# Shifted position scores loaded from SyncE's queue, full-size causal transposes, a row-sum spreading in four narrow pieces, and weight roundings moved later

## The chip, the cores and the metric

The kernel runs on all eight cores of one Trainium2 chip. Each core computes the rows of every sequence whose position is congruent to its own number modulo eight, so that causal work is spread evenly; no core waits for another. The metric is the device time of the slowest core in microseconds.

## The reference, cut to what matters

Two decoder layers work on x of shape (4, 512, 256), with 16 heads of 16:

```
x += tanh(g0)*xattn0(norm(x), ctx)   # scores = (q+rw)k + shift((q+rr)pos); causal; softmax; @v; @Wo
x += tanh(h0)*moe0(norm(x))          # 8 experts, top 2, linear: x @ Wi[e] @ Wo[e]
x += tanh(g1)*xattn1(norm(x), ctx)   # scores = qk - mask*10000; softmax; @v; @Wo
x += tanh(h1)*ffn1(norm(x))          # norm, attention across the batch, norm, 8 experts, top 2, gelu
```

In the first layer `_rel_shift` moves each query's position scores by an amount that depends on the query, and keys later than the query are masked.

## The kernel before, in words

A core holds 256 tokens (4 sequences of 64 queries) in two tiles of 128. A *unit* is one sequence, one pair of heads: 64 queries times 2 heads make the 128 rows of a score tile, 512 keys its columns. Each layer has 32 units; four units are a *group*, and eight units share one sequence.

The whole order of work is one list, written by `schedule` and `attend`. Every engine walks the same list and acts on the steps that concern it, so each engine's queue holds its work in the order of the list, and engines meet on semaphores. For a unit the steps are `scores` (three products of rounded parts on TensorE, L717, then VectorE adds the second term and finds the row's extreme, L1265), `exponentials` (ScalarE, L1044, with the row sum), `turn_p` (four transposes on TensorE, L794, copied out of the bank by ScalarE, L932), and per group `weigh` (16 products of values and turned probabilities, L810, and the spreading of inverse row sums to the output's layout, L813), `inverse` and `gather` on VectorE.

Between them lie fillers: `keys` (L766) and `values` (L779) of the next sequence, `fold` (L787), the product of the two matrices of an expert of the first layer, and `mix` (L845). The keys of the second layer (first of them at list step 154) need that layer's wk, which ScalarE rounds (L1022) and VectorE subtracts (L631); ScalarE's queue then holds the rounding of wv before it can drain those keys' banks.

*The shift.* `relative` computes a unit's position scores, ScalarE or VectorE copies them to `rel` (L942), and SyncE writes them to a scratch tensor in DRAM (L592) in rows whose pitch makes the shift. Two units form one row set r (16 in all). The step `skewed` reads them back, two DMAs for each r (L674): it waits for the write to land, for the filler values (`negs`) for r below 8, and from r = 4 on for the units that used the same buffer before. In the kernel before, these reads are issued from GpSimd's queue, which also holds `norm` (its power) and `split_context` (L681). SyncE's queue holds all other loads and the writes. In the list, the read of r = 6 and 7 stands just before `load_weights` (11 loads, among them four experts), the read of r = 8 and 9 between the loads of the second layer's wk and wv, and the read of r = 10 and 11 after the last four units' writes.

*The causal transposes.* `turned_tiles` says that of a unit's four 128-column blocks of probabilities the last two have rows only from 64 and from 96 on in the causal layer; `turn_p` transposed only these rows.

*The last stage.* The second layer's feed-forward takes eight experts for tile 0, then for tile 1. For each, `hidden` (L882), a transpose `turn_h` (L888) and `experts` (L903) run on TensorE. A product in full float32 is two passes; one *in parts* is three products of rounded operands (`float32r`) and needs the step `split` of its expert: ScalarE rounds w1 and w2 (L1092, L1093), VectorE subtracts (L1374, L1378), in place, so that for an expert that tile 0 takes in full the subtraction waits for tile 0's products. `SPLITS` and `SPLIT_AFTER` say which expert is split after which of the 18 iterations. Beside tile 0's experts runs tile 1's second block (norms, the attention across the batch, routing), placed by `SECOND_TILE`.

Of the kernel before, what the change touches and what calls it, by code (L numbers as in the profile page):

```python
# [18 lines left out]
P = 128  # L19
CORES = 8  # L20
B, L, D = 4, 512, 256
H, DH = 16, 16
# [122 lines left out]
FIRST_TILE = [0, 1, 3, 5, 7, 8, 9, 12, 13, 14, 15]  # L145
SECOND_TILE = [0, 0, 1, 2, 2, 3, 5, 5, 5, 6, 6, 6]

# [3 lines left out]
KEY_SETS = 4  # L151
FIRST_IN_PARTS = 4

SPLITS = list(range(FIRST_IN_PARTS, E)) + list(range(FIRST_IN_PARTS))
SPLIT_AFTER = [0, 1, 1, 2, 4, 5, 5, 7]

# [114 lines left out]
def program(nc, io, out):  # L271
# [5 lines left out]
    with stack:  # L277
# [244 lines left out]
        def _(sp):  # L522
# [26 lines left out]
            for step in STEPS:  # L549
# [32 lines left out]
                elif kind == "relative" and step[1] % ROWS == ROWS - 1:  # L582
# [6 lines left out]
                    for t in range(SPANS):  # L589

                        span, start = P // SPANS, L - SPAN * (t + 1)
                        sp.dma_start(shifted_rows(r % DRAM_SETS, start, L - start, t * QL // SPANS, QL // SPANS),  # L592
                                     rel[r % SETS][span * t:span * (t + 1), :, start:L]).then_inc(rel_written[r % SETS], 16)
                elif kind == "load_late":

# [38 lines left out]
        def _(pool):  # L634
# [11 lines left out]
            for step in STEPS:  # L646
                kind = step[0]
                if kind == "norm":
# [6 lines left out]
                    if j == 0:  # L655
                        pool.wait_ge(normed, TT)
                        for i in range(SETS):
                            for t in range(SPANS - 1):
                                rows = slice(t * P // SPANS, (t + 1) * P // SPANS)
                                pool.memset(skew[i][rows, :, SPAN * (t + 1):L], NEG).then_inc(skew_set, 1)  # L660
                        pool.wait_ge(skew_set, SETS * (SPANS - 1))
                elif kind == "skewed":

                    r = step[1]
                    if r % SETS == 0 and r < DRAM_SETS:
                        pool.wait_ge(negs_written[r // SETS], 16 * SETS)
                    pool.wait_ge(rel_written[r % SETS], 16 * SPANS * (r // SETS + 1))
                    if r >= SETS:
                        wait_drained(pool, ("scores", ROWS * (r - SETS) + ROWS - 1))
                    for t in range(SPANS):  # L670
                        span, first = P // SPANS, t * P // SPANS
                        rows = bass.AP(rel_rows[r % DRAM_SETS].tensor, rel_rows[r % DRAM_SETS].offset + first * ROWS * REL_ROW + LAST,
                                       [[ROWS * REL_ROW, span], [REL_ROW, ROWS], [1, SPAN * (t + 1)]])
                        pool.dma_start(skew[r % SETS][first:first + span, :, 0:SPAN * (t + 1)], rows).then_inc(skew_loaded[r % SETS], 16)  # L674
                elif kind == "split_weights" and step[1] == 0:
# [8 lines left out]
        def _(pe):  # L684
# [4 lines left out]
            for step in STEPS:  # L689
# [99 lines left out]
                elif kind == "turn_p":  # L789
                    u = step[1]  # L790
                    wait_exponentials(pe, u)
                    wait_free(pe, step)
                    for k, (first, at, size) in enumerate(TURNED[u // (B * SLOTS)]):
                        mm = pe.transpose(to[:, at:at + size], probs[u % 6][first:P, k * P:(k + 1) * P],  # L794
                                          const[first:P, C_IDENT + first:C_IDENT + P])
                elif kind == "weigh":
# [9 lines left out]
                    for k, (first, start, size) in enumerate(TURNED[n // B]):  # L806
                        for p in range(PAIRS):
# [4 lines left out]
                                      start=(k == 0), stop=(k == KT - 1), skip_group_check=True)  # L812
                    mm = pe.matmul(to[:, P:P + QL], expand[:, :, :, :].rearrange("p a h d -> p (a h d)"),  # L813
                                   const[:, C_QUERY:C_QUERY + QL], start=True, stop=True, skip_group_check=True)
                elif kind == "project_out":
# [657 lines left out]
```

## Time and profile before

| | |
|---|---|
| median of 3 runs | 326.41 us (323.06 to 327.49) |
| profiled execution | 323.61 us |
| span of its slowest core (core 0) | 321.8 us |
| spans of all cores | 310.5 to 321.8 us |
| busy share of that span | TensorE 84%, weight loads 64%, VectorE 60%, ScalarE 52%, GpSimd 13% |
| mean granted TensorE clock, core 0 | 0.919 |
| DMA moved | 35.95 MB |

The span runs from a core's first to its last instruction. A share of busy time is an average over stages that are bound by different things, and a matmul's recorded duration contains the time in which the next one already runs: what one costs is the distance to the start of the next. The granted clock is given as a share of 2.4 GHz; 0.50 is 1.2 GHz.

### The profile page before, as it was taken

What the parts mean: (1) busy time and instruction counts of PE and PEld (TensorE: products, weight loads), DVE (VectorE), ACT (ScalarE), POOL (GpSimd) and SP (SyncE); (2) the same over time, 40 slices, a digit from 0 to 9 for tenths busy, and PEclk for the clock granted to TensorE, in tenths of its full rate; (3) what the DMA queues carried; (4) which work ended last, traced back from release to release, by engine and by line L of the source; (5) the groups of instructions that cost most, each with busy time, mean ns of one, the idle gap of its engine ahead of it and who ended that gap; (6) DMA issues with size and microseconds to landing.
All of it is one profiled execution on the core that took longest, in us unless ns stands there. A gap on an engine that the chain in (4) does not pass through costs nothing.

```text
span 321.8 us, 5704 instructions; the slowest of 8 cores (310.5 to 321.8 us)
## 1 busy us (share of the span) xinstructions
PE 271.0 (84%) x1996; PEld 204.9 (64%) x1996; DVE 192.5 (60%) x491; ACT 167.7 (52%) x339; POOL 43.0 (13%) x71
## 2 busy tenths in 40 slices
PE   7768699989487977896997869698968699779995
PEld 5536577867265765684876657566545257569995
DVE  1477556566154353746456676679684799897333
ACT  1356156645362624342785624676862778865331
POOL 1455322441102003000000000001000100000000
PEclk9798879979558997999799989999997989999999
DMA  6918999599944713300001401999000000000000
GB/s 166 311 47 167 300 247 301 143 231 279 277 100 109 200 53 98 133 0 2 0 2 45 163 2 41 334 320 339 16 2 0 4 0 0 0 2 15 4 0 16
DMA packets 26123, 35.95 MB, mean 112 GB/s; under 512 B 2800, under 2 KB 18800, under 8 KB 25968
## 3 DMA queue, kind: packets, MB, share of 16 engines
q1 hardware_dynamic: 23312, 28.52, 30.6%
q0 software_dynamic: 2048, 6.29, 7.9%
q10 hardware_dynamic: 736, 0.79, 0.9%
q8 instruction: 16, 0.26, 0.4%
q14 instruction: 11, 0.09, 0.1%
HBM read 27.01 MB, written 8.59 MB: 111 GB/s over the span
## 4 chain that ended last, share of the span: by engine, by line
PE 52%; DVE 26%; issue 10%; DMA 5%; ACT 3%; POOL 1%; SPq 1%; ACTq 1%; POOLq 0%; DVEq 0%
PE bank L766 8%; PE bank L779 7%; PE bank L794 6%; PE bank L787 5%; PE bank L717 5%; PE bank L903 5%; PE bank L882 3%; PE bank L810 3%; DMA biases<-in_const 3%; DVE probs L1265 3%; DVE w_low L1378 3%; PE bank L845 2%; DMA scr_rel<-rel 2%; DVE w_low L1374 2%; PE bank L888 1%
## 5 line engine op out<-in xcount | busy, mean ns | idle before, releaser
L1044 ACT ACTIVATE probs<-probs,small 128x512 f32<-128x512 f32 x64 | 45.8, 716 | 7.5 <-DVE small L1265 7.2
L794 PE MATMUL bank<-const,probs 128*128 128x128 f32 (+2 forms) x256 | 45.2, 280 | 3.8 <-ACT turned_p L932 3.1
L794 PEld LDWEIGHTS bank<-const,probs 128*128 128x128 f32 (+2 forms) x256 | 32.2, 145 | 21.0 <-issue 11.9
L932 ACT ACTIVATE turned_p<-bank 128x352 f32<-128x352 f32 (+1 forms) x58 | 30.1, 520 | 22.5 <-PE bank L794 22.2
L1265 DVE CUSTOM_DVE_ANT_0 probs<-bank,skew 128x512 f32<-128x512 f32 x32 | 20.8, 688 | 8.6 <-PE bank L717 8.4
L674 POOL DMA_DIRECT2D skew<-scr_rel x32 | 19.0, 600 | 45.9 <-DVE small L1265 32.5
L653 POOL TENSOR_SCALAR small<-small 128x1 f32<-128x1 f32 (+1 forms) x11 | 2.4, 219 | 169.1 <-DVE small L1159 169.1
L1265 DVE CUSTOM_DVE_ANT_0 probs<-bank,mask_f 128x512 f32<-128x512 f32 x32 | 21.7, 689 | 5.4 <-PE bank L717 5.1
L717 PE MATMUL bank<-keys,query 32*128 32x512 f32 x192 | 19.3, 446 | 5.0 <-ACT rel L942 2.5
L779 PE MATMUL bank<-wv_high,ctx_high 128*128 128x256 f32 x64 | 20.0, 312 | 2.8 <-DVE attended L1284 1.8
L766 PE MATMUL bank<-ctx_high,wk_high 128*128 128x512 f32 x32 | 16.7, 520 | 5.8 <-issue 5.0
L787 PE MATMUL bank<-wo,wi 128*128 128x256 f32 x64 | 18.9, 447 | 2.1 <-DVE attended L1284 1.8
L779 PE MATMUL bank<-wv_high,ctx_low 128*128 128x256 f32 x64 | 18.6, 291 | 0.0
L779 PE MATMUL bank<-wv_low,ctx_high 128*128 128x256 f32 x64 | 18.6, 290 | 0.0
L787 PEld LDWEIGHTS bank<-wo,wi 128*128 128x128 f32 x64 | 13.6, 222 | 5.2 <-issue 3.0
L717 PE MATMUL bank<-pos_parts,rel_query 32*128 32x512 f32 x96 | 12.9, 481 | 4.7 <-DVE pos_parts L1214 2.7
L810 PE MATMUL bank<-turned_p,values 128*32 128x128 f32 (+2 forms) x512 | 16.0, 268 | 0.0
L717 PEld LDWEIGHTS bank<-keys,query 32*128 32x128 f32 x192 | 9.8, 190 | 9.5 <-DVE small L1265 3.8
L779 PEld LDWEIGHTS bank<-wv_high,ctx_high 128*128 128x128 f32 x64 | 12.7, 199 | 4.6 <-DVE attended L1284 2.5
L766 PE MATMUL bank<-ctx_low,wk_high 128*128 128x512 f32 x32 | 15.4, 480 | 0.0
L766 PE MATMUL bank<-ctx_high,wk_low 128*128 128x512 f32 x32 | 15.3, 477 | 0.0
L1306 DVE TENSOR_TENSOR folded_low<-bank,folded_high 128x512 fp32r<-128x512 f32 x8 | 5.5, 691 | 15.6 <-ACT folded_high L1012 15.6
(163 smaller groups left out, 623.1 us busy)
## 6 DMA issues: line engine op xcount, KB each, us to landing
w<-in_w SPq DMA_DIRECT2D x16, 512.0 KB, 9.4
scr_rel<-rel SPq DMA_DIRECT2D x16, 256.0 KB, 7.5
skew<-scr_rel POOLq DMA_DIRECT2D x16, 256.0 KB, 6.7
ctx<-in_ctx_T SPq DMA_DIRECT2D x4, 512.0 KB, 10.5
scr_rel<-rel SPq DMA_DIRECT2D x16, 128.0 KB, 6.5
skew<-scr_rel POOLq DMA_DIRECT2D x16, 128.0 KB, 5.5
wi<-in_L_WiT SPq DMA_DIRECT2D x8, 256.0 KB, 6.9
wo<-in_L_Wo SPq DMA_DIRECT2D x8, 256.0 KB, 7.4
```

Source lines behind the costliest of these rows:

```text
L674: pool.dma_start(skew[r % SETS][first:first + span, :, 0:SPAN * (t + 1)], rows).then_inc(skew_loaded[r % SETS], 16)
L717: mm = pe.matmul(psum(unit_step)[:, :], left[quarter(p), half, lefts, columns], right[quarter(p), half, rights, :], start=(i == 0), stop=( ...
L766: mm = pe.matmul(to[:, :], w[:, c, half * P:(half + 1) * P], rows[:, c, b * L:(b + 1) * L], start=(c + i == 0), stop=(c == KC - 1 and i == ...
L779: mm = pe.matmul(to[:, k * D:(k + 1) * D], rows[:, c, at:at + P], w[:, c, :], start=(c + i == 0), stop=(c == KC - 1 and i == len(terms) - 1))
L787: mm = pe.matmul(to[:, half * D:(half + 1) * D], wi[e % 4][:, c, half * P:(half + 1) * P], wo[e % 4][:, c, :], start=(c == 0), stop=(c == ...
L794: mm = pe.transpose(to[:, at:at + size], probs[u % 6][first:P, k * P:(k + 1) * P], const[first:P, C_IDENT + first:C_IDENT + P])
L810: pe.matmul(to[rows, first:P], values[b][:, k, at:at + 2 * DH], turned_p[(PAIRS * g + p) % 6][:, start:start + size], start=(k == 0), stop ...
L882: mm = pe.matmul(to[:, :], rows[:, c, tokens], w[:, e, c, :], start=(c + i == 0), stop=(c == KC - 1 and i == len(terms) - 1))
L903: mm = pe.matmul(to[:, 0:D], rows[:, f, :], w[:, f, :], start=(f + i == 0), stop=(f == F // P - 1 and i == len(terms) - 1))
L932: ins = eng.tensor_copy(to, src) if on_vector(u) else eng.activation(to, src, ACT.Copy)
L1044: act.activation(probs[u % 6][:, :], probs[u % 6][:, :], ACT.Exp, bias=bias, scale=-1.0, accum_out=acc).then_inc(exp_done, 1)
L1265: dve.tensor_tensor_reduce(probs[u % 6][:, :], psum(step)[:, :], other, 1.0, MOST, ALU.add, ALU.min, to).then_inc(drains(step), 1)
```

## The change

It makes four edits. (1) The step `skewed` is acted on by SyncE instead of GpSimd, at the same place in the list, with the same waits; GpSimd no longer waits for its own fill of the masked part. (2) `turn_p` transposes all 128 rows of every block, the last block first, each result starting as many columns earlier as it has rows too many; a later transpose overwrites the surplus of an earlier one. (3) The spreading of row sums is done by four products with 32 columns of weights instead of one with 128. (4) For tile 0 six experts instead of four are computed in full float32, three of the eight splits come one or more iterations after tile 0's last expert, three others later too, and parts of tile 1's second block come one iteration earlier.

```diff
-SECOND_TILE = [0, 0, 1, 2, 2, 3, 5, 5, 5, 6, 6, 6]
+SECOND_TILE = [0, 0, 1, 1, 2, 3, 4, 4, 5, 5, 6, 6]
-FIRST_IN_PARTS = 4
+FIRST_IN_PARTS = 6
-SPLIT_AFTER = [0, 1, 1, 2, 4, 5, 5, 7]
+SPLIT_AFTER = [0, 1, 5, 6, 7, 8, 9, 10]
@@ block.sync
+                elif kind == "skewed":
+
+                    r = step[1]
+                    if r % SETS == 0 and r < DRAM_SETS:
+                        sp.wait_ge(negs_written[r // SETS], 16 * SETS)
+                    sp.wait_ge(rel_written[r % SETS], 16 * SPANS * (r // SETS + 1))
+                    if r >= SETS:
+                        wait_drained(sp, ("scores", ROWS * (r - SETS) + ROWS - 1))
+                    for t in range(SPANS):
...
+                        if r < SETS and t == 0:
+                            sp.wait_ge(skew_set, SETS * (SPANS - 1))
+                        sp.dma_start(skew[r % SETS][first:first + span, :, 0:SPAN * (t + 1)], rows).then_inc(skew_loaded[r % SETS], 16)
@@ block.gpsimd
-                        pool.wait_ge(skew_set, SETS * (SPANS - 1))
-                elif kind == "skewed":
...
-                        pool.dma_start(skew[r % SETS][first:first + span, :, 0:SPAN * (t + 1)], rows).then_inc(skew_loaded[r % SETS], 16)
@@ block.tensor, turn_p
-                    for k, (first, at, size) in enumerate(TURNED[u // (B * SLOTS)]):
-                        mm = pe.transpose(to[:, at:at + size], probs[u % 6][first:P, k * P:(k + 1) * P],
-                                          const[first:P, C_IDENT + first:C_IDENT + P])
+                    for k, (first, at, size) in reversed(list(enumerate(TURNED[u // (B * SLOTS)]))):
+                        mm = pe.transpose(to[:, at - first:at + size], probs[u % 6][:, k * P:(k + 1) * P], const[:, C_IDENT:C_IDENT + P])
@@ block.tensor, weigh
-                    mm = pe.matmul(to[:, P:P + QL], expand[:, :, :, :].rearrange("p a h d -> p (a h d)"),
-                                   const[:, C_QUERY:C_QUERY + QL], start=True, stop=True, skip_group_check=True)
+                    for p in range(PAIRS):
+                        mm = pe.matmul(to[2 * DH * p:2 * DH * (p + 1), P:P + QL], expand[:, p, :, :].rearrange("p h d -> p (h d)"),
+                                       const[:, C_QUERY:C_QUERY + QL], start=True, stop=True, skip_group_check=True)
```

## Rows read from the trace of the kernel before

**Rows 1.** Page, shares of the chain that ended last, by engine.

```profile
PE 52%; DVE 26%; issue 10%; DMA 5%; ACT 3%; POOL 1%; SPq 1%; ACTq 1%; POOLq 0%; DVEq 0%
```

**Rows 2.** Windows: length, then busy time of PE, PEld, DVE, ACT, POOL, clock, DMA.

```profile
62.00:90.00 28.00, 21.25 (x178) 15.13 (x169) 13.52 (x36) 12.92 (x29) 8.10 (x13) 0.79 0.94 241
90.00:163.00 73.00, 64.12 (x478) 49.68 (x476) 35.20 (x102) 34.47 (x81) 6.34 (x12) 0.89 0.27 77
163.00:248.00 85.00, 70.33 (x688) 52.44 (x681) 58.27 (x187) 47.97 (x115) 3.92 (x10) 0.96 0.38 119
```

**Rows 3.** Timeline, PE: four causal transposes, the next product; chain: eight full ones.

```profile
53.12 0.76 PE L794 MATMUL bank<-const,probs 128*128 128x128 f32 x4
53.81 0.50 PE L766 MATMUL bank<-ctx_high,wk_high 128*128 128x512 f32 x1
...
217.35 0.88 PE bank L794 x8
```

**Rows 4.** Timeline, PE: a group's weighing, the spreading, what follows.

```profile
111.28 0.82 PE L810 MATMUL bank<-turned_p,values 128*32 128x128 f32 x32
112.02 0.43 PE L813 MATMUL bank<-const,expand 128*128 128x64 f32 x2
112.39 0.51 PE L717 MATMUL bank<-keys,query 32*128 32x512 f32 x4
```

**Rows 5.** SyncE's DMA issues: three of the timeline; durations of all writes; wv's landings.

```profile
62.49 0.61 SPq L559 DMA_DIRECT2D wq<-in_L_WqT  x1
...
76.19 0.58 SPq L567 DMA_DIRECT2D wk<-in_L_WkT  x1
...
78.89 0.37 SPq L570 DMA_DIRECT2D wv<-in_L_WvT  x1
...
L592 SPq DMA_DIRECT2D scr_rel<-rel x32: 574/610/2045, 23.1 to 92.5; - x32
...
DMA to landing us min/median/max: 10.2/10.5/10.8
```

**Rows 6.** Timeline, GpSimd: two of its issues of shifted reads.

```profile
63.11 3.50 POOL L674 DMA_DIRECT2D skew<-scr_rel  x6
...
79.11 1.17 POOL L674 DMA_DIRECT2D skew<-scr_rel  x2 [10.56 <-DVE small L1265]
```

**Rows 7.** The chain from 84 us on (start, us, what); timeline of ScalarE.

```profile
84.37 5.04 issue
89.42 5.46 PE bank L766 x12
...
95.75 0.75 PE bank L810 x32
...
87.04 1.11 ACT L1022 ACTIVATE wk_high<-wk 128x512 fp32r<-128x512 f32 x1 [5.37 <-DMA wk<-in_L_WkT]
...
89.76 0.63 ACT L1022 ACTIVATE wv_high<-wv 128x512 fp32r<-128x512 f32 x1
...
92.41 0.60 ACT L973 ACTIVATE keys<-bank 128x512 fp32r<-128x512 f32 x1 [0.49 <-PE bank L766]
```

**Rows 8.** The last stage: PE timeline; chain; subtraction durations; ScalarE's exponential.

```profile
264.34 1.88 PE L882 MATMUL bank<-w,xT 128*128 128x512 f32 x4
266.06 1.24 PE L903 MATMUL bank<-w,hiddenT 128*128 128x256 f32 x5
...
289.30 1.38 PE bank L882 x6
...
292.56 1.38 PE bank L882 x6
...
L1374 DVE TENSOR_TENSOR w_low<-w,w_high x8: 1218/1224/1227, 255.4 to 290.2; 128x1024 fp32r<-128x1024 f32 x8
...
288.64 0.66 PE L888 MATMUL bank<-const,hidden 128*128 128x128 f32 x4 [1.54 <-ACT hidden L1071]
...
268.17 0.26 ACT L1057 ACTIVATE s_probs<-s_probs 128x64 f32<-128x64 f32 x1
```

More of the change, by code:

```diff
@@ L593, in _ @@
                                      rel[r % SETS][span * t:span * (t + 1), :, start:L]).then_inc(rel_written[r % SETS], 16)
+                elif kind == "skewed":
[6 more added lines that the diff above has]
+                    for t in range(SPANS):
+                        span, first = P // SPANS, t * P // SPANS
+                        rows = bass.AP(rel_rows[r % DRAM_SETS].tensor, rel_rows[r % DRAM_SETS].offset + first * ROWS * REL_ROW + LAST,
+                                       [[ROWS * REL_ROW, span], [REL_ROW, ROWS], [1, SPAN * (t + 1)]])
+                        if r < SETS and t == 0:
+                            sp.wait_ge(skew_set, SETS * (SPANS - 1))
+                        sp.dma_start(skew[r % SETS][first:first + span, :, 0:SPAN * (t + 1)], rows).then_inc(skew_loaded[r % SETS], 16)
                 elif kind == "load_late":
@@ L660, in _ @@
                                 pool.memset(skew[i][rows, :, SPAN * (t + 1):L], NEG).then_inc(skew_set, 1)
-                        pool.wait_ge(skew_set, SETS * (SPANS - 1))
-                elif kind == "skewed":
[L664 to L673, printed above, removed]
-                        pool.dma_start(skew[r % SETS][first:first + span, :, 0:SPAN * (t + 1)], rows).then_inc(skew_loaded[r % SETS], 16)
                 elif kind == "split_weights" and step[1] == 0:
```

## The prediction

> **What bounds it now.** The spans first: core 0 sets the time with 321.8 us, 1.8 less than its execution's own 323.6. The median of the three runs, 326.4, stands 0.9% above that execution. I take the sum off both and name a time between them, nearer the median. A difference of 2%, 6.5 us, is about what a measurement of this kernel can tell from no change.
>
> Then the chain: TensorE holds 52% of it, VectorE 26%, DMA and unexplained waiting ("issue") 15% [rows 1]. The stretches say where that is. From 90 to 163 us, the rest of the first attention, TensorE is busy 64.1 of 73 us while VectorE and ScalarE stand under half; from 163 to 248 us it has 70.3 of 85, VectorE 58.3 [rows 2]. From 62 to 90 us the DMA engines are 94% busy and TensorE only 21.3 of 28 [rows 2]: transfers bind there.
>
> **Transposes.** A causal unit's four take 53.81 - 53.12 = 0.69 us to the next product's start; eight full ones take 0.88 in the chain, so four take 0.44 [rows 3]. The change saves 0.25 per unit though it streams more. The short ones cost more than full ones because each change of the number of rows leaves the array waiting. Of 32 units, 13 come before the wait at 84.37 (3.3 us), 19 behind it (4.8 us). How much reaches the end lies between the chain's 52% and TensorE's busy share there, 64.1/73 = 88%. I take 75%, nearer the latter because the other engines have room: 3.6 us behind the wait, ends 2.5 and 4.8. The 3.3 ahead of it count only as they move the transfers, below. The bank copies on ScalarE read the same columns as before, so they cost nothing new.
>
> A page would have it the other way. The Trainium skill, "TensorE: Matmul & The Clock Gate", section Back-to-back issue gap, puts a product at its columns over 2.4 GHz plus 2.5 ns; as an estimate from that page the full blocks' 160 more columns would add 0.07 us per unit, 2.1 us in all, instead of saving 8.
>
> **Spreading.** From its start to the next one's is 112.39 - 112.02 = 0.37 us [rows 4]. As four narrow pieces it is eight passes; the 32 passes of weighing take 112.02 - 111.28 = 0.74, so 0.023 each, 0.19 together. It also joins the weighing's shape, so one change of shape goes in the first layer; in the second it only moves behind the spreading, where full transposes follow. Bounds per group: 0 (the passes are no cheaper and a change is added) and 0.35 (all of it but the passes' floor). I take 0.2 for six groups of the first layer behind the wait and 0.1 for eight of the second, 2.0 us, of which 70% reaches the end: 1.4, ends 0 and 3.5.
>
> **Reads on SyncE's queue.** This is the largest term and the least sure. ScalarE waits 5.37 us for wk until 87.04; wv, issued at 78.89, needs 0.37 to issue and 10.2 to land, so it is there at 89.5, just ahead of its rounding at 89.76 [rows 5, 7]. TensorE waits 5.04, then needs 5.46 for twelve products of 512 columns, where later six such take 1.38, so at the half clock, and weighs again at 95.75 [rows 7, 8].
>
> GpSimd had issued the reads of r = 6 to 9 from 63.11 on and those of r = 10 and 11 from 79.11 on [rows 6], beside SyncE's loads. Now they stand in the list's order: r = 6, 7 ahead of the 11 loads, r = 8, 9 between wk and wv, r = 10, 11 behind both. One r is 384 KB; at the stretch's 241 GB/s [rows 2] that is 1.6 us. So wk has three reads' bytes less ahead of it (r = 8, 9 and the first of 10, 4.8 us), wv has two (3.2 us). Against that stand SyncE's own issues, as it now asks for four DMAs more ahead of wk and eight ahead of wv. With 0.61, the median of its writes [rows 5], that is 2.4 and 4.9 us. SyncE runs there without a pause and its issues stretch to 2.05 when transfers back up, so part of that time would be waiting anyway; I count half, 2.4 for wv. The start moves 1.7 us earlier, since six units and one group before 62 us are shorter. That makes wv 3.2 - 2.4 + 1.7 = 2.5 earlier, at 87.0.
>
> What is then late is ScalarE's queue behind wv: from the rounding's start to the end of the first keys' copy it took 92.41 + 0.60 - 89.76 = 3.25 us, with 0.49 of it waiting [rows 7]; VectorE's half of the drain adds some 0.7 as an estimate from that copy's 0.60. TensorE has run the keys in the meantime, wk being there, so it weighs at about 87.0 + 0.2 + 3.2 + 0.7 = 91.1 instead of 95.75, 4.6 earlier. I take 4.0. Bounds: wk and wv at their best and the clock kept, 7 us gained; every extra issue exposed at its longest, the slow rival below.
>
> Nearer the front, r = 0 to 3 are asked for 1 to 5 us later, behind a load and behind each other's waits, and the writes of r = 6, 7 and the second filler values behind them. Their users come 6 us or more after the reads land today, except r = 0, whose read I expect barely in time; in return the third write no longer shares the engines with them. I take 0, bounds 2 lost and 2 gained. The reads of r = 12 to 15 fall between folds' loads, on empty transfer engines, with tens of microseconds to spare. GpSimd loses nothing else.
>
> **The last stage.** Four expert products (two hidden, two output) become full float32. A hidden one then costs 266.06 - 264.34 = 1.72 instead of 1.38, so 0.34 more, the outputs about alike: 1.3 us on TensorE [rows 8]. VectorE loses four of the seven splits ahead of tile 1's routing, each two subtractions of 1.22 [rows 8], about 9 us, and two subtractions of parts. TensorE had mostly not been waiting for them: one wait of 1.54 us at 288.64, for a gelu whose table was held up behind tile 1's routing, is plainly VectorE's backlog [rows 8], and with smaller ones of its kind I estimate 3.5 us, a little over twice that row. Against it, the batch attention is asked for an expert earlier, but its exponential at 268.17 [rows 8] stands in ScalarE's queue behind the same fourth gelu as before, so TensorE, arriving some 3 us sooner, should wait about 2 us there. The three splits moved into tile 1's loop take 2.4 us of VectorE in an iteration of 292.56 - 289.30 = 3.26 [rows 8], leaving little for its two other operations; two iterations of slack cover that. If that cover is gone, it costs some tenths three times. Net 3.5 - 1.3 - 2 = 0.2 us gained; bounds 3 each way, for one more or one fewer wait of this kind.
>
> **Sum.** 3.6 + 1.4 + 4.0 + 0 + 0.2 = 9.2 us. From the execution's 323.6 that gives 314.4, from the median 317.2. I predict 316. The likeliest case's own range is 311 to 320.
>
> **Rivals.**
>
> *Everything lands well* (chance 0.17). wk and wv come so early that the wait vanishes and the half clock with it (7 instead of 4), the freed VectorE gives 3 in the last stage, and 88% of TensorE's savings count. 7 + 4.2 + 1.8 + 3 = 16, so 308 from the execution, 310 from the median; 309. For: DMA is nearly full in that stretch, so order of bytes is what matters. Against: ScalarE's queue behind wv.
>
> *TensorE's time is not on the path* (0.20). The other engines' latencies fill the gaps, 40% counts, and wv comes hardly earlier: 1.9 + 0.8 + 1.3 = 4, so 320 from the execution, 322 from the median; 321. For: the chain's 26% VectorE. Against: that engine is under half busy from 90 to 163.
>
> *SyncE's queue becomes the bound* (0.10). This ends slower. Its place is between 62 and 90 us: SyncE issues without pause, and eight more reads ahead of wv at its longest 2.05 [rows 5] are 16.4 us. With wv 16 us later the gains of 5.2 elsewhere (3.6 + 1.4 + 0.2) leave 11 lost, 336; with half of that, 8 us, 3 are lost, 328, which I take. It decides from wv landing some 5 us later than today, at 95. For: no pause in SyncE's queue. Against: its issues are long because transfers back up, and it is not bytes that grow. The Trainium skill speaks for this rival: "Perfetto Trace Analysis", section DMA Optimizations, advises balancing DMAs over the issuing engines when issuing is what binds.
>
> *Full transposes do not get cheaper* (0.03). If the 0.69 lay in the bank's hand-over and not in the shapes, the 3.6 and most of the earlier start go, some 5 of the 9: 321. The Trainium skill's issue gap above is this rival's rule; the full transposes' 0.11 each in this very kernel speak against it.
>
> **How the numbers follow.** The forecast has 0.50. The range reaches from below the best rival to the third, 306 to 325, and leaves out the slow rival and tails of the rest. Faster by over 2%: 0.45 of the forecast's 0.50 and the 0.17, 0.62. Within 2%: 0.05, 0.20, 0.03 and a small part of the slow rival, 0.30. Slower by over 2%: 0.08.
>
> **What would show it.** Transposes: a causal unit at 0.44 to the next start. Spreading: eight passes in about 0.2. Reads: ScalarE's wait for wk gone or under 1 us and the rounding of wv near 87; a longer wait shows the slow rival. Last stage: the start of tile 1's steady loop within 3 us of its old distance from tile 0's first expert, with a new wait ahead of the batch attention's transposes. The forecast is wrong if the weighing now at 95.75 comes later than 94, or if 90 to 163 shortens by less than 3 us.

## The result, and the profile after

The changed kernel takes 317.7 us (median of six runs, 313.2 to 335.8) where the kernel before, on the same chip, takes 326.8 (323.1 to 327.6). The ratio is 0.971, with an interval of 0.965 to 0.977: 2.9% or some 9.5 us faster, as forecast (316, faster). On a second chip the ratio was 0.979 (0.972 to 0.987), some 6.8 us. A few runs in which one half of the chip ran at a lower clock are left out of these ratios. The profiled execution took 315.08 us; core 6 sets its span.

The page of the changed kernel: its head, busy times and the shares of its chain:

```profile
span 313.3 us, 5873 instructions; the slowest of 8 cores (307.7 to 313.3 us)
PE 256.2 (82%) x2080; PEld 197.7 (63%) x2080; DVE 189.2 (60%) x489; ACT 165.7 (53%) x339; POOL 24.4 (8%) x39
PE 47%; DVE 23%; issue 9%; ACT 8%; DMA 7%; SPq 3%; POOL 2%; DVEq 0%; ACTq 0%
```

TensorE's share of the chain falls from 52% to 47% [rows 1], while DMA and SyncE's queue take 10% of it instead of 6%. The stretches, in the columns of rows 2; the last two are the last stage of the kernel before and of the changed one:

```profile
60.00:85.00 25.00, 16.83 (x148) 12.67 (x147) 12.97 (x34) 11.69 (x26) 0.00 (x0) 0.88 0.87 229
85.00:150.00 65.00, 53.25 (x509) 43.75 (x507) 35.06 (x102) 33.01 (x81) 1.57 (x4) 0.97 0.37 98
150.00:232.00 82.00, 68.13 (x723) 51.81 (x720) 56.44 (x182) 46.83 (x112) 3.92 (x10) 0.92 0.43 124
...
245.00:322.00 77.00, 65.79 (x370) 51.20 (x369) 52.92 (x106) 43.90 (x65) 2.35 (x6) 0.97 0.01 4
232.00:313.00 81.00, 69.23 (x356) 52.43 (x356) 51.44 (x104) 43.79 (x65) 2.36 (x6) 0.93 0.01 4
```

The stretches begin and end at the same places of the work as those of rows 2, roughly: 28 us became 25, 73 became 65, 85 became 82, and the last stage went from 77 to 81. The last group's spreading, before (core 0) and after (core 6):

```profile
244.55 0.69 PE L813 MATMUL bank<-const,expand 128*128 128x64 f32 x2
...
231.38 0.44 PE L814 MATMUL bank<-const,expand 128*32 128x64 f32 x8
```

On these two slowest cores everything up to the last spreading is 13.2 us shorter, and the last stage gives 4.7 back: 8.5, the difference of the two spans. The forecast had 9.0 and a gain of 0.2.

But a slowest core is one of eight, and the eight differ by more than the change brings. The means over all eight cores of the same two executions, with the earliest and the latest core:

| | third weighing | last spreading | end |
|---|---|---|---|
| before | 90.3 (85.4 to 95.7) | 238.7 (231.8 to 244.6) | 316.3 (310.5 to 321.8) |
| changed | 87.2 (83.8 to 89.4) | 229.4 (226.8 to 231.4) | 311.0 (307.7 to 313.3) |

On the mean the part up to the last spreading gains 9.2 us and the last stage loses 4.0: 5.2 in all. **So the forecast's 9.0 was right and its last stage was wrong by 4 us; the slowest core gained as much as forecast only because the cores also drew together,** by 3.3 us more than the mean in this pair, for which the forecast had no term.

*Around wk and wv.* ScalarE's roundings, SyncE's issues, and TensorE's next weighing, from the timelines after:

```profile
80.33 1.11 ACT L1023 ACTIVATE wk_high<-wk 128x512 fp32r<-128x512 f32 x1 [5.45 <-DMA wk<-in_L_WkT]
84.84 0.63 ACT L1023 ACTIVATE wv_high<-wv 128x512 fp32r<-128x512 f32 x1 [1.86 <-DMA wv<-in_L_WvT]
...
72.42 0.61 SPq L567 DMA_DIRECT2D wk<-in_L_WkT  x1
73.14 1.28 SPq L592 DMA_DIRECT2D scr_rel<-rel  x2
74.52 2.85 SPq L608 DMA_DIRECT2D skew<-scr_rel  x4
77.42 0.59 SPq L570 DMA_DIRECT2D wv<-in_L_WvT  x1
...
82.72 0.76 PE L767 MATMUL bank<-ctx_high,wk_high 128*128 128x512 f32 x1 [6.15 <-issue]
...
88.45 0.79 PE L810 MATMUL bank<-turned_p,values 128*32 128x128 f32 x29 [0.83 <-ACT turned_p L933]
```

wk is asked for at 72.42 instead of 76.19 and wv at 77.42 instead of 78.89 [rows 5], although four reads (2.85 us) now stand between them. wv lands 7.4 us after its issue instead of 10.8. The weighing that stood at 95.75 [rows 7] starts at 88.45, 7.3 us earlier; on the mean of the eight cores it is 3.1. And the wait is still there on this core: ScalarE waits 5.45 us for wk and TensorE 6.15, as much as before, only earlier. Not on all: on four of the eight cores ScalarE's wait for wk is 0 to 1.2 us after, where before the shortest two were 1.1 and 1.4.

*The products.* Causal transposes and the product behind them, then a group's weighing and spreading, after:

```profile
120.08 0.66 PE L795 MATMUL bank<-const,probs 128*128 128x128 f32 x4
120.49 0.47 PE L846 MATMUL bank<-folded_high,xT_high 128*128 128x512 f32 x1
...
101.23 0.82 PE L810 MATMUL bank<-turned_p,values 128*32 128x128 f32 x32
101.87 0.30 PE L814 MATMUL bank<-const,expand 128*32 128x64 f32 x8
102.09 0.97 PE L718 MATMUL bank<-keys,query 32*128 32x512 f32 x12
```

Four full transposes take 0.41 us to the next start here, where the short ones took 0.69 [rows 3] to 0.75. Over the causal units behind the wait that go straight on to the next product, on all cores, it is 0.45 on average instead of 0.69: 0.35 to 0.42 ahead of keys, values and `mix`, 0.44 ahead of a fold, 0.53 ahead of a weighing. Weighing and spreading take 0.86 instead of 1.11 [rows 4].

*The last stage.* TensorE's timeline after, around the batch attention's transposes (L862), and in the kernel before (L861):

```profile
255.83 1.88 PE L883 MATMUL bank<-w,xT 128*128 128x512 f32 x4
259.95 0.69 PE L862 MATMUL bank<-const,crossed 128*128 128x128 f32 x2 [2.25 <-DVE crossed L1361]
261.12 2.07 PE L868 MATMUL bank<-wout,crossedT 128*128 128x256 f32 x4 [0.47 <-ACT crossedT L1063]
262.98 3.62 PE L904 MATMUL bank<-w,hiddenT 128*128 128x256 f32 x8
```

```profile
273.41 0.44 PE L861 MATMUL bank<-const,crossed 128*128 128x128 f32 x2
274.32 1.13 PE L867 MATMUL bank<-wout,crossedT 128*128 128x256 f32 x4 [0.47 <-ACT crossedT L1062]
275.29 1.89 PE L903 MATMUL bank<-w,hiddenT 128*128 128x256 f32 x8
```

The bracket is the idle time ahead and what ended it. Before, the transposes followed without one (on two of the eight cores there was one, of 0.92 us). After, TensorE idles 2.25 us for VectorE's sums, and what comes behind takes about twice as long: the projection 2.07 instead of 1.13, the expert's output 3.62 instead of 1.89. The window says what that is; the granted clock is the column behind the engines:

```profile
259.00:265.00 6.00, 4.57 (x11) 3.45 (x12) 2.32 (x5) 0.38 (x1) 0.43 (x2) 0.58 0.00 0
```

0.58 over these 6 us: for most of them 1.2 instead of 2.4 GHz. The wait, 2.24 or 2.25 us, stands on all eight cores after, and the last stage takes 80.4 to 82.1 us there, against 77.1 to 78.7 before.

*At the front.* VectorE's first score, the DMA behind it in the chain, after; then GpSimd's issue of the same reads in the kernel before, on its slowest core:

```profile
30.82 2.59 SPq L608 DMA_DIRECT2D skew<-scr_rel  x4
...
31.52 7.43 DMA skew<-scr_rel
...
39.09 0.69 DVE L1266 CUSTOM_DVE_ANT_0 probs<-bank,skew 128x512 f32<-128x512 f32 x1 [2.64 <-DMA skew<-scr_rel]
```

```profile
27.70 2.56 POOL L674 DMA_DIRECT2D skew<-scr_rel  x4 [4.78 <-DMA scr_rel<-rel]
```

The read is asked for 3.1 us later, and after, the first score of every core waits for it; before, none did. The slowest cores lose nothing by it (39.49 before, 39.09 after), the early ones do: the earliest first score goes from 34.2 to 36.7 us, the mean from 37.2 to 38.3.

### The profile page after: what moved, and what is told of

Its sections match the earlier page's. It is cut to its first block, busy times and chain, and to the rows that moved or that the text cites. A ratio compares the mean times of both kernels' runs of the same rounds, so it can differ in the third digit from the quotient of the medians.

```text
span 313.3 us, 5873 instructions; the slowest of 8 cores (307.7 to 313.3 us)
## 1 busy us (share of the span) xinstructions
PE 256.2 (82%) x2080; PEld 197.7 (63%) x2080; DVE 189.2 (60%) x489; ACT 165.7 (53%) x339; POOL 24.4 (8%) x39
## 4 chain that ended last, share of the span: by engine, by line
PE 47%; DVE 23%; issue 9%; ACT 8%; DMA 7%; SPq 3%; POOL 2%; DVEq 0%; ACTq 0%
PE bank L780 6%; PE bank L904 5%; PE bank L795 5%; PE bank L767 4%; PE bank L788 4%; PE bank L718 4%; DVE probs L1266 3%; PE bank L883 3%; PE bank L846 3%; PE bank L810 2%; DMA skew<-scr_rel 2%; DMA wv<-in_L_WvT 2%; PE bank L854 2%; DMA x<-in_x 2%; SPq L592 2%
## 5 line engine op out<-in xcount | busy, mean ns | idle before, releaser
L795 PE MATMUL bank<-const,probs 128*128 128x128 f32 x256 | 39.9, 284 | 4.0 <-ACT turned_p L933 3.2
L795 PEld LDWEIGHTS bank<-const,probs 128*128 128x128 f32 x256 | 30.1, 144 | 12.8 <-ACT probs L1045 5.2
L718 PE MATMUL bank<-keys,query 32*128 32x512 f32 x192 | 18.5, 432 | 3.1 <-DVE small L1266 2.2
L767 PE MATMUL bank<-ctx_high,wk_high 128*128 128x512 f32 x32 | 15.2, 476 | 6.9 <-issue 6.1
L788 PE MATMUL bank<-wo,wi 128*128 128x256 f32 x64 | 15.5, 385 | 2.7 <-DVE attended L1285 1.9
L810 PEld LDWEIGHTS bank<-turned_p,values 128*32 128x32 f32 x512 | 12.8, 113 | 4.1 <-issue 4.0
L746 PE MATMUL bank<-const,xn 128*128 128x128 f32 x20 | 4.1, 297 | 13.2 <-DVE xn L1173 13.2
L788 PEld LDWEIGHTS bank<-wo,wi 128*128 128x128 f32 x64 | 11.6, 190 | 4.9 <-issue 3.7
L1072 ACT ACTIVATE hidden<-bank 128x512 f32<-128x512 f32 x16 | 9.6, 598 | 8.2 <-PE bank L883 7.9
L767 PE MATMUL bank<-ctx_high,wk_low 128*128 128x512 f32 x32 | 13.8, 432 | 0.0
```

The source lines that it names most:

```text
L718: mm = pe.matmul(psum(unit_step)[:, :], left[quarter(p), half, lefts, columns], right[quarter(p), half, rights, :], start=(i == 0), stop=( ...
L767: mm = pe.matmul(to[:, :], w[:, c, half * P:(half + 1) * P], rows[:, c, b * L:(b + 1) * L], start=(c + i == 0), stop=(c == KC - 1 and i == ...
L788: mm = pe.matmul(to[:, half * D:(half + 1) * D], wi[e % 4][:, c, half * P:(half + 1) * P], wo[e % 4][:, c, :], start=(c == 0), stop=(c == ...
L795: mm = pe.transpose(to[:, at - first:at + size], probs[u % 6][:, k * P:(k + 1) * P], const[:, C_IDENT:C_IDENT + P])
L810: pe.matmul(to[rows, first:P], values[b][:, k, at:at + 2 * DH], turned_p[(PAIRS * g + p) % 6][:, start:start + size], start=(k == 0), stop ...
L1072: act.activation(hidden[e % 2][:, :], psum(step)[:, :], ACT.Gelu).then_inc(drains(step), 1)
```

## The experiments

The theory: wk and wv come earlier because the bytes of later reads no longer go ahead of them (not because of which engine asks); short transposes cost by the number of changes of rows; and the last stage loses because the batch attention's transposes are asked for an expert too early, which starts a half-clock stretch. The rivals: the queue of the issuing engine matters in itself; the transposes' length matters, not the changes; the last stage loses on the two more experts in full float32.

**One part at a time.** Reads on SyncE alone; full transposes alone; the three lists of the last stage alone; all but these lists; the spreading alone.

```diff
# e1: before, with the step "skewed" taken from GpSimd's block to SyncE's
# e2: before, with the loop of turn_p as changed
# e3: before, with SECOND_TILE, FIRST_IN_PARTS and SPLIT_AFTER as changed
# e4: changed, with these three lists as before
# e7: before, with the four narrow products of the spreading
```

> Only the reads of the shifted scores move to SyncE's queue; transposes, spreading and last stage are the kernel before's. Theory A (the order of bytes): wk and wv have fewer reads ahead of them, so the third weighing comes 2 to 5 us earlier than in the kernel before and the whole is 2 to 5 us faster, ratio 0.985 to 0.994. Rival B (the queue makes no difference, all of the gain before 90 us was shorter TensorE work): within 1 us, ratio 0.997 to 1.003. Rival C (the late first read costs what wk gains): slower by 1 to 3 us on every core whose inputs land early.

> Only the causal transposes become full-size. Theory A (changes of the array's shape cost 0.25 us per unit, 32 units, three quarters on the path behind the wait for wk): the stretch from the third weighing to the first unit of the second layer shortens by 4 to 6 us, what is saved ahead of the wait is lost in it, and the whole is 4 to 6 us faster, ratio 0.981 to 0.988. Rival B (columns cost, as a gap worked out from columns would have it): slower by up to 2 us.

> Only the last stage is the new one: six experts of tile 0 in full float32, later splits, tile 1's second block earlier. Theory A (TensorE now waits some 2 us for the batch attention's result and then runs at the half clock): gelu 0 to gelu 8 takes 44 to 45 us on most cores instead of 38 to 41, the whole is 3 to 5 us slower, ratio 1.009 to 1.015. Rival B (the longer last stage of the full change comes from its other edits, for instance from where the clock stood on entering it): no more than 1 us slower, ratio below 1.003.

> The full change with the last stage of the kernel before. Theory A: 4 us faster than the full change, so 309 to 313 against 326, ratio 0.95 to 0.96, and gelu 0 to gelu 8 back at 38 to 41 us. Rival B: the same as the full change, ratio 0.968 to 0.974.

> Only the spreading of row sums is in four narrow pieces. Theory A: from the end of the weighing to the next product 0.2 us less in the first layer, 0.1 in the second; of 2.4 us about 1.5 reach the end, ratio 0.994 to 0.997. Rival B: nothing, as the eight passes and a change of shape behind them cost what they replace.

| kernel | ratio to before | interval | us by the ratio |
|---|---|---|---|
| reads on SyncE | 0.987 | 0.973 to 1.000 | -4.3 |
| full transposes | 0.996 | 0.990 to 1.001 | -1.4 |
| spreading | 1.000 | 0.995 to 1.005 | 0 |
| last stage | 1.013 | 0.997 to 1.030 | +4.3 |
| all but the last stage | 0.964 | 0.953 to 0.975 | -11.6 |

Of these only "all but the last stage" is told from zero by its time, and it rests on three runs, the last stage on two. The expectations for the transposes (0.981 to 0.988) and the spreading (0.994 to 0.997) were missed. The profiles say more, taken as the mean over the eight cores of each, in us:

| kernel | start of the third weighing | from it to the last spreading | from there to the end |
|---|---|---|---|
| before | 90.3 | 148.4 | 77.6 |
| reads on SyncE | 86.5 | 147.3 | 77.7 |
| full transposes | 90.6 | 142.9 | 77.7 |
| spreading | 90.9 | 146.6 | 77.5 |
| last stage | 90.6 | 148.2 | 81.2 |
| changed | 87.2 | 142.2 | 81.6 |
| changed, again | 86.8 | 142.4 | 81.9 |

Each part works in one column: the reads take 4 off the first, the transposes 5.5 off the second, the spreading perhaps 1 to 2, and the last stage adds 4 to the third. Kernels that are alike in the third column differ by 0.2 us there, in the second by about 1. The first is the least steady: the kernel of the test of rows and length below has 93.1.

Full transposes alone win little in the slowest core's time. On TensorE in that kernel (core 0), at the wait for wk:

```profile
89.75 0.77 PE L766 MATMUL bank<-ctx_high,wk_high 128*128 128x512 f32 x1 [9.69 <-issue]
...
95.89 0.82 PE L809 MATMUL bank<-turned_p,values 128*32 128x128 f32 x32
```

It idles 9.69 us instead of 5.04 [rows 7] and weighs at 95.89 instead of 95.75: all that was saved ahead of the wait is lost in it, on the mean of the cores too (90.6 against 90.3). Only the part behind it counts. From the third spreading to the sixteenth this kernel takes 144.4 us where the kernel before takes 148.1 (core 0 in both).

The spreading alone shows its 0.25 us per group of the first layer on TensorE and nothing in the time:

```profile
108.38 0.82 PE L810 MATMUL bank<-turned_p,values 128*32 128x128 f32 x32
...
109.24 0.98 PE L717 MATMUL bank<-keys,query 32*128 32x512 f32 x12
```

The last stage alone shows the same mishap as the whole change, in a kernel that is otherwise the one before:

```profile
273.07 0.44 PE L861 MATMUL bank<-const,crossed 128*128 128x128 f32 x2 [2.24 <-DVE crossed L1360]
273.98 2.07 PE L867 MATMUL bank<-wout,crossedT 128*128 128x256 f32 x4 [0.47 <-ACT crossedT L1062]
275.85 2.55 PE L903 MATMUL bank<-w,hiddenT 128*128 128x256 f32 x8
```

Its time, +1.3%, doesn't exclude zero, but in its profile the wait stands on all eight cores and the last stage takes 80.5 to 81.7 us, a loss of 3 to 4.

The first four times sum to -1.4 us, while the kernel with three of these parts gains 11.6 and the whole change 9.5. The intervals, up to 11 us wide, leave room for that. By the stages the four parts sum to -7.5 us where the changed kernel has -5.2. One could think that what the transposes save ahead of the wait counts once wk comes earlier; it doesn't show: the third weighing starts at 86.5 with the reads alone and at 87.2 and 86.8 with the transposes as well.

**The batch attention one expert later** (all else as changed).

```diff
-SECOND_TILE = [0, 0, 1, 1, 2, 3, 4, 4, 5, 5, 6, 6]
+SECOND_TILE = [0, 0, 1, 1, 2, 3, 5, 5, 5, 6, 6, 6]
```

> The full change, but of tile 1's second block the transposes of the batch attention and what follows them come where the kernel before has them, one expert later. Theory A (TensorE asks for that result before it can be there, waits 2.3 us and is then at the half clock for about 6 us): the wait ahead of those transposes goes, the products behind them run at the full clock, and the time from the last spreading to gelu 8 falls from 50.4 to 46 to 48 us; the whole is 2 to 4 us faster than the full change, ratio to the kernel before 0.958 to 0.966. Rival B (the two more experts in full float32 and the splits in tile 1's loop cost it): that time stays at 49 to 50 us, ratio as the full change, 0.971.

Measured 310.8 us (310.4 to 312.7), ratio 0.966 (0.960 to 0.972). Core 5, which sets its span of 308.8:

```profile
231.18 0.44 PE L814 MATMUL bank<-const,expand 128*32 128x64 f32 x8
...
261.41 0.38 PE L862 MATMUL bank<-const,crossed 128*128 128x128 f32 x2
262.54 1.13 PE L868 MATMUL bank<-wout,crossedT 128*128 128x256 f32 x4 [0.74 <-ACT crossedT L1063]
263.50 1.89 PE L904 MATMUL bank<-w,hiddenT 128*128 128x256 f32 x8
```

This pair of traces settles the last stage. The last spreading starts at 231.18 here and 231.38 in the changed kernel; both run the same instructions, in another order around this place; here no wait stands ahead of the transposes and the projection has its 1.13 back; the end is at 308.8 instead of 313.3. So 4.3 us hang on this one place: 2.25 of waiting, and 0.9 + 1.7 + 0.2 more for the projection, the output and the next transposes (0.78 for 0.60) at the lower clock. That is 5.1, of which small waits on the other side, such as 0.74 instead of 0.47 ahead of the projection, take some back. The two more experts in full float32, the later roundings and one part of tile 1's second block that comes earlier are in both kernels: from the last spreading to the end the kernel before takes 77.3 us (244.55 to 321.81), this one 77.6 (231.18 to 308.76), so together they are worth nothing. It is so on every core: 77.4 to 77.6 us here, on the mean 77.5 against 77.6 before.

**The order of the bytes, without SyncE.** The kernel before, its GpSimd holding the reads of r = 8 and 9 until wk has landed, and of r = 10 and 11 until wv has.

```diff
                     pool.wait_ge(rel_written[r % SETS], 16 * SPANS * (r // SETS + 1))
+                    if r in (8, 9):
+                        pool.wait_ge(wk_loaded[1], 16)
+                    elif r in (10, 11):
+                        pool.wait_ge(wv_loaded[1], 16)
```

> The kernel before, all reads still issued by GpSimd, but the reads of r = 8 and 9 wait for the second layer's wk to have landed and those of r = 10 and 11 for wv. Theory A (what counts is which bytes go ahead of wk and wv): the time from the twelfth score to the rounding of wk falls by 1.5 us or more against the kernel before, as in the run with only the reads moved, and the whole is 2 to 5 us faster, ratio 0.985 to 0.994. Rival B (SyncE's queue itself does it, for instance because GpSimd's descriptors are slower or share the engines otherwise): no gain, ratio 0.997 to 1.003.

Ratio 0.988 (0.981 to 0.995), the same gain as from the reads on SyncE (0.987), with GpSimd still asking. ScalarE on its slowest core:

```profile
80.60 1.13 ACT L1026 ACTIVATE wk_high<-wk 128x512 fp32r<-128x512 f32 x1
83.14 0.64 ACT L1026 ACTIVATE wv_high<-wv 128x512 fp32r<-128x512 f32 x1
```

Neither waits for its load any more, on any core; they stood at 87.04 and 89.76 [rows 7]. The third weighing starts at 85.7 us on the mean of the cores (90.3 before). The reads are held longer here than in the change, until the loads have landed, so it is not the same order; but the order alone, with no read moved to SyncE, gives a gain as large.

**Changes of rows or length.** The kernel before, with the last two causal blocks both taken from row 64 (one change of rows less, 32 more rows streamed). Its two runs give no ratio; the distances are what it shows.

```diff
-first = k * P // KT if causal and k >= KT // 2 else 0
+first = P // 2 if causal and k >= KT // 2 else 0
```

> The kernel before, with the last two causal blocks both transposed from row 64 on (64 and 64 rows instead of 64 and 32). Theory A (each change of the number of rows costs): the second of the two follows the first after 0.11 us, a unit takes 0.60 us to the next product instead of 0.69. Rival B (a short transpose costs 0.20 wherever it stands): a unit stays at 0.69.

The same place of the work in the kernel before, in this one, and changed:

```profile
132.47 0.82 PE L794 MATMUL bank<-const,probs 128*128 128x128 f32 x4
133.22 0.50 PE L845 MATMUL bank<-folded_high,xT_high 128*128 128x512 f32 x1
```

```profile
131.43 0.70 PE L794 MATMUL bank<-const,probs 128*128 128x128 f32 x4
132.06 0.50 PE L845 MATMUL bank<-folded_high,xT_high 128*128 128x512 f32 x1
```

0.75, then 0.63, and 0.41 in the changed kernel (120.08 to 120.49 above). Over the same units of all cores the medians are 0.69, 0.58 and 0.44. One kind fewer is 0.11 cheaper wherever the unit stands, though it streams more. What the two further changes cost, to the short rows and back, depends on what follows: 0.22 ahead of `mix`, 0.14 ahead of a fold, 0.05 ahead of a weighing, whose products are of another shape. So a change of rows costs, but not one fixed price. The Trainium skill, "TensorE: Matmul & The Clock Gate", section Back-to-back issue gap, would by its formula for an isolated product have made the full blocks dearer by some 0.07 per unit, an estimate from that page; here they are 0.25 cheaper on average.

**The changed kernel again, and two ways on from the later batch attention**, all on one chip: the loads of experts 2 and 3 behind wv instead of ahead of wk; and the reads of r = 0 to 3 on GpSimd.

```diff
# e10, SyncE
-                    for e in range(4):
+                    for e in range(2):
                         load_expert(e)
...
                     sp.dma_start(wv[:, :, :], chunked(io["L1_WvT"])).then_inc(wv_loaded[1], 16)
+                    for e in range(2, 4):
+                        load_expert(e)
# e11: GpSimd acts on "skewed" for r < 4, with a semaphore for each, SyncE for the rest
```

> The changed kernel as it is, on the same chip as the next two. Its ratio to the kernel before should fall near the 0.971 it had, and it should lie some 4.5 us above the two kernels that have the batch attention's transposes one expert later.

> The changed kernel with the batch attention's transposes one expert later, and with the loads of experts 2 and 3 of the fold (four loads of 256 KB) asked for behind wv instead of ahead of wk. If wk waits for bytes and issues that stand ahead of it on SyncE's queue, 1 MB less at some 250 to 350 GB/s is 3 to 4 us: ScalarE's wait of 5.4 us for wk falls to 1 or 2, wk_high starts near 77 instead of 80.3, and the time falls by 2 to 4 us against the same kernel without this (310.8). If the queue is not what wk waits for (its buffer comes free late, or the transfer itself takes its 5 us), the wait stays above 4 and the time stays within 1 us. If the fold then waits for experts 2 and 3, the gain is given back between 90 and 115 us: no change or some us slower.

> The changed kernel with the batch attention's transposes one expert later, and with the reads of r = 0 to 3 asked for by GpSimd again, each with a semaphore of its own, the rest by SyncE. It puts a price on the one loss that the trace of the changed kernel shows at the front: the read of r = 0 is asked for at 30.8 us instead of 24.8 to 27.7 and the first score waits for it. If that loss reaches the end, the first product of the probabilities starts 2 to 3 us earlier and the time falls by 2 to 3 us. If the stretch up to 84 us is bound by the transfers, as it was before, the earlier start is spent in a longer wait for wk and the time stays within 1 us.

| kernel | median us | ratio to before | interval |
|---|---|---|---|
| changed, again | 317.9 | 0.979 | 0.972 to 0.987 |
| experts 2, 3 behind wv | 310.1 | 0.956 | 0.950 to 0.962 |
| first reads on GpSimd | 313.2 | 0.967 | 0.960 to 0.972 |

The first reads bring nothing over the later batch attention alone (0.966). The price expected for the late read of r = 0 isn't there in the slowest core's time: its first score, at 38.86 us, is as late as in the changed kernel, since its own inputs come late; a core that is ahead anyway has its first score at 35.44 (core 5) and ends at 302.0.

With experts 2 and 3 out of the way, ScalarE on the slowest core (2), and TensorE behind it:

```profile
75.64 1.13 ACT L1025 ACTIVATE wk_high<-wk 128x512 fp32r<-128x512 f32 x1 [0.59 <-DMA wk<-in_L_WkT]
81.40 0.63 ACT L1025 ACTIVATE wv_high<-wv 128x512 fp32r<-128x512 f32 x1 [3.10 <-DMA wv<-in_L_WvT]
...
85.00 0.79 PE L812 MATMUL bank<-turned_p,values 128*32 128x128 f32 x29 [3.53 <-ACT turned_p L935]
...
92.72 3.63 PE L790 MATMUL bank<-wo,wi 128*128 128x256 f32 x8 [1.93 <-DVE attended L1287]
```

The wait for wk went from 5.45 to 0.59, so what stood ahead of wk on SyncE's queue was what it waited for. The Trainium skill, "DMA: Bandwidth & Descriptors", section Queues, rings and completion order, has each DMA engine consume the descriptors of a queue's ring in order, and this agrees. But the wait went over to wv (3.10), and the folds behind run at the half clock (3.63 us for eight products that take 1.89 at the full one), so that the group weighed next comes at 101.1 and spreads at 101.70, in the changed kernel at 101.87. The gain of 1% over the later batch attention alone does not show on this core; over all eight the third weighing starts at 84.2 us on the mean instead of 86.9, and the end is at 304.5 instead of 306.1.

**And the reads of r = 8 and 9 behind wv as well.**

```diff
+                if step[1] not in (8, 9): load_skewed(step[1])
...
                     sp.dma_start(wv[:, :, :], chunked(io["L1_WvT"])).then_inc(wv_loaded[1], 16)
+                    for r in (8, 9):
+                        load_skewed(r)
```

> As the kernel with the loads of experts 2 and 3 behind wv, and also with the reads of r = 8 and 9 (768 KB) asked for behind wv instead of ahead of it. In that kernel the wait for wk had gone (0.59 us), but ScalarE then waited 3.10 us for wv, TensorE 3.53 us behind that, and TensorE ran the folds behind it at the half clock, so that the group weighed next at 101.70 was as late as without the edit. If the waits go over from one load to the next in the order of the bytes, wv's rounding comes some 2 to 3 us earlier (near 78.5), TensorE's wait is under 1.5 us, the clock stays up, the same group is weighed near 97 and the time falls by 2 to 4 us from 310. If the read of r = 8 is then what is late, VectorE waits for it ahead of the score of unit 16 and the time stays within 1 us; if the transfers as a whole bind up to there, so that nothing is gained by order, it stays within 1 us too, with the wait at wv as long as before.

Median 309.6, ratio 0.951 (0.943 to 0.960): no longer distinguishable from the one before it (0.950 to 0.962), so the 2 to 4 us were not measured. The mean end over the eight cores is 304.0, with 304.5 there. Core 2 (306.3 us; the slowest has 306.7):

```profile
76.57 1.11 ACT L1029 ACTIVATE wk_high<-wk 128x512 fp32r<-128x512 f32 x1
79.10 0.65 ACT L1029 ACTIVATE wv_high<-wv 128x512 fp32r<-128x512 f32 x1
...
90.52 3.50 PE L794 MATMUL bank<-wo,wi 128*128 128x256 f32 x8 [3.61 <-DVE attended L1291]
```

Both waits are gone, as on the slowest core (4), where the roundings start at 79.10 and 81.63. The group weighed next starts at 98.72 on core 2, where it was 101.1 without this edit and near 97 was expected. The next wait is TensorE's for VectorE's gather (3.61 us), with the half clock behind it again. On core 4 the twelve products of the keys still run at the half clock (5.26 us), and the third weighing starts only at 87.67. These last two kernels beat both the one before and the changed one, whose intervals (0.965 to 0.977, 0.972 to 0.987) lie above theirs.

## Why the prediction came out as it did

**Transposes: the mechanism and the size right.** It took 0.44 for four full ones and 0.25 saved; over the units of all cores the rows give 0.45 and 0.25. Behind the wait that is the forecast's 4.8 us of TensorE's time. Alone, the stretch behind the wait is 3.7 us shorter on core 0 and 5.5 on the mean of the cores, so more of it arrived there than the 75% taken (3.6, ends 2.5 and 4.8). In the time of the whole kernel alone it is 1.4 us and not told from zero. That the saving ahead of the wait would be lost in it, if nothing else changed, was shown outright (9.69 us of waiting). That 1.7 us of it would count once the transfers are reordered was not seen.

**Spreading: 1.4 us, neither shown nor excluded.** The price per group was right (0.25 against 0.2). The time alone is 1.000, give or take 1.6 us; the stretch behind the wait is 1.8 us shorter on the mean, little more than what kernels alike in it differ by.

**Reads: forecast 4.0 (4.6 at the weighing); measured 3.1 at the weighing on the mean of the cores, 7.3 between the slowest ones.** The bytes were priced right on the mean: two reads ahead of wv were to be 3.2 us, and its landing shrank by 3.3 on the mean, from 9.7 to 6.4 (on the slowest cores from 10.8 to 7.4; the 10.2 that the forecast takes is the landing of the first layer's wv, 0.6 less). The net of SyncE's own issues (2.4 later) and an earlier start (1.7) was right on the mean too: wv was to be asked for 0.7 later and is asked for 0.9 later, at 77.0 instead of 76.1. The two terms by themselves are not shown: with the reads alone moved, and nothing ahead of them shorter, it is asked for at 75.8. The rounding of wv starts 2.4 us earlier, at 83.4 instead of 85.8, where 2.5 was forecast.

On the slowest cores it is 4.9 earlier (84.84), as wv is asked for 1.5 us earlier there, and the way from the rounding to the weighing is 3.6 us instead of 6.0, where 4.1 was forecast. The forecast took its rows from the latest of eight cores. Before, four cores start the third weighing at 92.8 to 95.7 us and four at 85.4 to 87.8; after, all eight between 83.8 and 89.4. The late ones gain, the early ones hardly do. The reads do this, not chance alone: in the five profiled kernels whose reads are GpSimd's as before, the latest core is at 93.2 to 95.9, in the five profiled kernels that keep the change's order of reads and loads around wk and wv, at 88.2 to 89.9. Alone, this part measures 4.3 us (0 to 8.8). The sign given for it, the wait for wk gone or under 1 us, came on three of the eight cores; on the slowest 5.45 us remain, with experts' loads still ahead of wk. The rival in which SyncE's queue becomes the bound fell. The advice that spoke for it, the Trainium skill, "Perfetto Trace Analysis", section DMA Optimizations, to balance DMAs over the issuing engines, is for a kernel that issuing binds. Here it didn't: one queue or two, in the right order, gave the same gain (0.987 and 0.988).

**The front: taken at 0,** and no gain was found in undoing it, though the read of r = 0 does come late and costs the early cores some 2 us at their first score.

**The last stage: the step that failed.** The forecast was a gain of 0.2 within 3 us each way; it lost 4.7 (4.0 on the mean of the cores), outside these bounds. Its 2 us of waiting at this very place was right (2.25). Missing was the half clock behind a wait of that size, 2.8 us more, which the rows of before already showed after another wait (5.46 us for twelve products [rows 7]). Mis-sized was the gain from VectorE's freed time: 3.5 against 1.3 of dearer products was to leave 2.2, and the pair with the later batch attention leaves nothing (77.6 against 77.3).

**Sum.** Forecast 9.0 + 0.2. On the mean of the cores 9.2 - 4.0 = 5.2; between the slowest cores 13.2 - 4.7 = 8.5. The first part was right, the last stage was wrong, and what hid it in the total is that the cores drew together, which no term stood for. How much of that is the reads' doing and how much the chance of single executions stays open; on the second chip the changed kernel gained 6.8 us, less than the 9.5 here.

## What to carry to other kernels

When a load is late, look at what stands ahead of it, on its own queue and on the others, and reorder before changing engines; then look for the wait that takes its place, as it did three times here (wk, wv, the gather). Cost a wait on TensorE with the clock that may follow it: 2.25 us of idling cost 4.3. Four transposes of equal shape were cheaper here than shorter ones of differing rows (0.44 against 0.69 us). And compare all cores, not only the slowest of each side: the same change is worth 3.1 us or 7.3 at one place, by the choice of cores.

## What was not expected of the hardware

One change fewer of the number of rows between TensorE's transposes saved 0.11 us; the two others were worth 0.05 to 0.22 together, by what followed them. SyncE's issues stretch with the traffic: a read took 0.55 to 0.96 us on its queue after, and loads of one kind 0.47 to 2.28 in the kernel before, so the time a queue needs isn't a sum of fixed issues. And the length of a wait doesn't tell alone what the clock does behind it. After 1.93 us of waiting for the gather, eight folds ran in 3.63 us in the kernel with experts 2 and 3 behind wv (the eight ahead of the wait in 3.01, so partly at the half clock already), in 3.21 on the slowest core of the last kernel and in 1.97 in the one with the first reads on GpSimd. In these last two the eight folds ahead of the wait had run alike, in 1.99 us, at the full clock. What decides between them these runs don't show.
